# Layer 0: a second, narrower ring of g for the rows above and below; x loaded once a row; queries cast on VectorE

**Trace summary.** How to read it: one execution, slowest core, us unless ns; L and a number is a source line. 1 busy time by engine, 2 the same in 40 slices (tenths; PEclk the granted TensorE clock), 3 DMA queues, 4 the chain that set the end, 5 groups by cost and what they waited for, 6 DMA issues and landing times.

```text
span 5814.9 us, 184085 instructions
## 1 busy us (share of the span) xinstructions
PE 5401.6 (93%) x76678; PEld 3885.0 (67%) x77246; DVE 4724.6 (81%) x9870; ACT 3476.9 (60%) x6699; POOL 2924.2 (50%) x3129
## 2 busy tenths in 40 slices
PE   4999999999999997899999999999999999999999
PEld 3666667667666665566666666666666666666666
DVE  2677667767776777799999999899899899889898
ACT  1666666666666665456656656656556556556556
POOL 1444434444443444356555556556556556555555
PEclk9999999999999999899999999999999999999999
DMA  5454554544545552100100100100100100100000
GB/s 124 103 111 103 106 107 108 115 102 107 113 103 106 111 115 72 59 12 12 45 12 12 45 12 14 45 12 12 45 12 12 45 12 14 45 12 12 12 12 14
DMA packets 608088, 326.71 MB, mean 56 GB/s; under 512 B 571707, under 2 KB 573161, under 8 KB 602985
## 3 DMA queue, kind: packets, MB, share of 16 engines
q1 hardware_dynamic: 607273, 314.98, 22.7%
HBM read 206.63 MB, written 108.28 MB: 54 GB/s over the span
## 4 chain that ended last, share of the span: by engine, by line
PE 32%; DVE 26%; issue 1%; ACT 1%; DMA 0%; SPq 0%; POOL 0%; POOLq 0%; ACTq 0%
DVE part_max L1427 15%; PE o_ps L1179 8%; PE st_ps L1164 7%; PE mx_ps L1136 5%; PE st_ps L1162 4%; DVE probs_low L1026 4%; PE mx_ps L1143 2%; PE m_ps L1127 2%; DVE y_sb L1453 2%; DVE y_hl L1459 2%; PE m_ps L1192 1%; PE m_ps L1158 1%; DVE o_sb L1449 1%; DVE o_sb L1444 1%; PE m_ps L1193 1%
## 5 line engine op out<-in xcount | busy, mean ns | idle before, releaser
L1026 POOL TENSOR_TENSOR probs_low<-probs 128x512 f16<-128x512 f32 x1728 | 1830.7, 1066 | 1437.0 <-ACT probs L1327 1415.9
L1327 ACT ACTIVATE probs<-st_ps 128x512 f32<-128x512 f32 x2592 | 1522.6, 594 | 880.3 <-PE st_ps L1164 859.8
L1427 DVE TENSOR_REDUCE part_max<-mx_ps 128x1 f32<-128x512 f32 (+1 forms) x2900 | 1670.6, 624 | 50.6 <-PE mx_ps L1136 44.4
L1164 PE MATMUL st_ps<-q_hl,k_hi 128*128 128x512 f32 x2592 | 1515.3, 585 | 1.5 <-DVE q_mx L1437 1.5
L1179 PE MATMUL o_ps<-v_t,probs 128*128 128x129 f16 x10368 | 1329.2, 223 | 2.6 <-DVE o_sb L1449 2.3
L1179 PEld LDWEIGHTS o_ps<-v_t,probs 128*128 128x128 bf16 x10368 | 930.1, 98 | 519.1 <-issue 357.5
L1179 PE MATMUL o_ps<-v_t,probs_low 128*128 128x65 f16 x10368 | 1028.3, 194 | 0.0
L840 POOL TENSOR_TENSOR probs_low<-probs 128x400 f16<-128x400 f32 x576 | 491.7, 854 | 952.6 <-ACT probs L675 952.6
L1136 PE MATMUL mx_ps<-k_hi,q_hl 128*128 128x512 f32 (+1 forms) x2720 | 888.9, 383 | 26.7 <-DVE part_max L1427 26.0
L1179 PEld LDWEIGHTS o_ps<-v_t,probs_low 128*128 128x128 f16 x10368 | 860.9, 99 | 43.1 <-issue 43.1
L1026 DVE TENSOR_TENSOR probs_low<-probs 128x512 f16<-128x512 f32 x864 | 812.5, 940 | 86.0 <-ACT probs L1327 81.5
(11 more groups left out here) (161 smaller groups left out, 8434.3 us busy)
## 6 DMA issues: line engine op xcount, KB each, us to landing
g_far<-layer_g SPq DMA_DIRECT2D x96, 720.0 KB, 6.8
x_lead<-in_x_dram SPq DMA_DIRECT2D x96, 384.0 KB, 6.0
x_row<-in_x_dram SPq DMA_DIRECT2D x96, 384.0 KB, 5.2
layer_out<-z_row SPq DMA_DIRECT2D x96, 384.0 KB, 6.7
x_sb<-layer_out SPq DMA_DIRECT2D x32, 1152.0 KB, 9.2
out_dram<-res SPq DMA_DIRECT2D x144, 256.0 KB, 2.0
layer_g<-g_parts SPq DMA_DIRECT2D x96, 288.0 KB, 2.6
gr_win<-rgb_fields_padded SPq DMA_DIRECT2D x480, 33.5 KB
```

The source lines that it names most:

```text
L1026: eng.tensor_tensor(probs_low[:, kt % RING_P, :], probs[:, kt % RING_P, :], prob_high(kt), ALU.subtract).then_inc(done, 1)
L1164: pe.matmul(st_ps[:, kt % 2, :], k_hi[:, kt * P:(kt + 1) * P], q_hl[:, u, :], start=False, stop=True).then_inc(st_done, 1)
L1327: act.activation(probs[:, kt % RING_P, :], st_ps[:, kt % 2, :], ACT.Exp).then_inc(exp_done, 1)
L1427: dve.tensor_reduce(part_max[:, part:part + 1], mx_ps[:, at % MX, 0:min(SUB, KEYS - part % SUBS * SUB)], AX.X, ALU.max).then_inc(mx_reduce ...
```

**Old kernel.**

| what | value |
|---|---|
| median of three runs | 5,800.75 us |
| the profiled execution's own time, its span | 5,817.06 us, 5,814.9 us |
| layer 0, about | from the start to 2,330 us |
| the stretch looked at, 1000 to 1960 us | 254 tiles, 42.3 rows, 22.7 us a row |
| DMA busy in that stretch | 0.51, 109 GB/s |
| a query cast on ScalarE (L641), mean | 575 ns, two a row |
| mask and maximum on VectorE (L756), mean | 571 ns, one a tile |
| copy to p_t_low on VectorE (L764), mean | 477 ns, one a tile |
| copy to p_t on ScalarE (L680), mean | 671 ns, one a tile |

**Computes.**

```python
g  = neighborhoods(conv1x1(x, g_w, g_b))          # 64 channels, 17 taps, 8 frames
th = neighborhoods(conv1x1(x, theta_w, theta_b))
ph = conv1x1(x, phi_w, phi_b)                     # the queries
attn = softmax(einsum('pfc,pck->pfk', ph, th))    # k runs over 8 frames x 17 taps
y = einsum('pfk,pkc->pfc', attn, g)
out = conv1x1(y, W_w, W_b) + rgb_branch + x
```

**Modification.** The rows at distance 3 and the middle row (far) keep 10 columns a strip. The rows above and below (near) keep 6 columns, 48 keys each; both lie in one block of 96 keys, in a ring of their own (g_near), which is loaded from HBM two rows ahead. A tile has 240 + 96 = 336 keys in 4 blocks instead of 400 in 5. x is loaded once a row, five rows ahead, into a ring of seven which all its readers share. The queries' bias and cast (q_all) go from ScalarE to VectorE; ScalarE keeps b_all. Several rings have two slots instead of three.

```diff
-        g_far = sb("g_far", [KB, RING, TILES * NSTRIPS, GP * CI], BF16)
+        g_far = sb("g_far", [FAR, GF, TILES * NSTRIPS, GP * CI], BF16)
+        g_near = sb("g_near", [KB, 2, TILES * NSTRIPS, GP * CI], BF16)
...
-        x_lead = sb("x_lead", [P, R3, F, WIDTH])
-        x_row = sb("x_row", [P, R3, F, WIDTH])
+        x_rows = sb("x_rows", [P, XR, F, WIDTH])
...
+            def load_near(t):
+                keys = g_dram[t, 2:PW, :, :].rearrange("x f k -> (x f) k")
+                sp.dma_start(g_near[near_half(t) * NEAR:(near_half(t) + 1) * NEAR, t % 2, :, :],
+                             windows(keys, NEAR, TILES * NSTRIPS, STRIP)).then_inc(near_loaded[t % 2], 16)
...
+            for r in range(HEIGHT):
+                if r + AHEAD < HEIGHT:
+                    if r >= 2:
+                        sp.wait_ge(z_ready, r * 2 - 2)
+                    load_x(r + AHEAD)
+                if r >= 2:
                     sp.wait_ge(z_ready, r * 2 - 2)
...
+                if r + 1 < HEIGHT:
+                    if r >= 2:
+                        sp.wait_ge(pv_done, (r - 1) * TILES)
+                    load_window(r + 1)
+                if r + 2 < HEIGHT:
+                    if r >= 1:
+                        sp.wait_ge(pv_done, r * TILES)
+                    load_near(r + 2)
+                if r + LEAD < HEIGHT:
+                    store_g(r + LEAD)
+                    load_far(r + LEAD)
...
+                pieces = ((0, 3 * FAR, slice(a, a + 7, 3), 0, FAR_COLS),
+                          (3 * FAR, NKEYS, near_slots(r), 2, NEAR_COLS))
+                for at, end, slots, skip, width in pieces:
                     for j in range(NSTRIPS):
                         c0 = ct * TILE_COLS + j * STRIP_COLS
-                        mm = pe.matmul(s_ps[j * STRIP:(j + 1) * STRIP, ct % 2, at * KB:(at + n) * KB],
...
+                        mm = pe.matmul(s_ps[j * STRIP:(j + 1) * STRIP, ct % 2, at:end],
...
-                for k, slot in enumerate(block_slots(u)):
+                for k in range(BLOCKS):
                     for p, parts in ((p_t, GP), (p_t_low, GP - 1)):
                         for j in range(NSTRIPS):
...
+                            if k < 3:
+                                keys, g = FAR, g_far[:, far_slots(r)[k] % GF, at, 0:parts * CI]
+                            else:
+                                keys, g = KB, g_near[:, (r + 1) % 2, at, 0:parts * CI]
...
-                act.activation(q_all[0:CI, slot, :, h * HF:(h + 1) * HF],
-                               bank[0:CI, 0:HALF].rearrange("p (f c) -> p c f", f=HF),
-                               ACT.Identity, bias=B_PH[0:CI]).then_inc(ph_ready, 1)
...
+            def take_q(h, r, bank):
+                dve.wait_ge(ph_done, r * 2 + h + 1)
+                dve.tensor_scalar(q_all[0:CI, r % R2, :, h * HF:(h + 1) * HF],
+                                  bank[0:CI, 0:HALF].rearrange("p (f c) -> p c f", f=HF), B_PH[0:CI], None,
+                                  ALU.add).then_inc(q_ready, 1)
...
+                    if ct in (3, 4) and ahead:
+                        take_q(ct - 3, r + 1, (mc_ps, mb_ps)[ct - 3])
```

More of the change, by code:

```diff
@@ L174, in layer0 @@
     NSTRIPS = P // STRIP
-    BLOCKS = TAPROWS
-    KB = STRIP_KEYS
-    NKEYS = BLOCKS * KB
+    FAR, NEAR = FAR_COLS * F, NEAR_COLS * F
+    KB = 2 * NEAR
+    NKEYS = 3 * FAR + KB
+    BLOCKS = 4
     RK = TAPROWS * WIN
     LEAD = 4
+    AHEAD = 5
     HF = F // 2
@@ L250, in layer0 @@
         w_ready = sem("w_ready0")
-        lead_loaded = [sem(f"lead_loaded{u}") for u in range(R3)]
-        row_loaded = [sem(f"row_loaded{u}") for u in range(R3)]
+        x_loaded = [sem(f"x_loaded0{u}") for u in range(XR)]
         win_loaded = [sem(f"win_loaded{u}") for u in range(R3)]
-        g_loaded = [sem(f"g_loaded{u}") for u in range(R3)]
+        far_loaded = [sem(f"far_loaded{u}") for u in range(R2)]
+        near_loaded = [sem(f"near_loaded{u}") for u in range(R2)]
         th_done = sem("th_done")
@@ L285, in layer0, with times, near_half @@
         z_ready = sem("z_ready0")
-        stored = [sem(f"stored0{u}") for u in range(R3)]
+        stored = [sem(f"stored0{u}") for u in range(R2)]
         WIN_DMAS = TAPROWS
         NCONST = 20
-        def ring3(it, row, dmas=1):
-            return it * (RING // R3 * 16 * dmas) + 16 * dmas * (row // R3 + 1)
+        def times(row, ring, dmas=1):
+            return 16 * dmas * (row // ring + 1)
         def high(tensor):
             return tensor.bitcast(BF16).rearrange("p (n half) -> p n half", half=2)[:, :, 1]
-        def rows_loop(eng, step):
-            for r in range(HEIGHT):
-                step(r, r, 0, r)
+        def near_half(row):
+            return row // 2 % 2
         block = ctx.enter_context(nc.Block())
@@ L349, in _ @@
             sp.dma_start(rgb_mask[:, :], rgb_mask_dram).then_inc(consts, 16)
[L350 to L354, removed]
+            for t in range(AHEAD):
+                load_x(t)
+            load_window(0)
             sp.wait_ge(zeroed, 1)
             for x0 in (0, 3 + WIDTH):
-                for r0, n in ((0, KB), (KB, HEIGHT - KB)):
+                for r0, n in ((0, FAR), (FAR, HEIGHT - FAR)):
@@ L390, in _ @@
-            rows_loop(sp, step)
+                load_far(t)
+                if t == 1:
+                    sp.wait_ge(zeroed, 2)
+                    for n in range(2):
+                        load_near(n)
+            for r in range(HEIGHT):
[4 more added lines that the diff above has]
+                if r >= 2:
+                    sp.wait_ge(z_ready, r * 2 - 2)
+                    sp.dma_start(x1_dram[:, :, r - 2:r - 1, :].rearrange("f c r w -> c f (r w)"),
+                                 z_row[:, r % R2, :, :]).then_inc(stored[r % R2], 16)
+                if r + 1 < HEIGHT:
[9 more added lines that the diff above has]
+                    load_far(r + LEAD)
@@ L393, in _ @@
                 sp.dma_start(x1_dram[:, :, r:r + 1, :].rearrange("f c r w -> c f (r w)"),
-                             z_row[:, r % R3, :, :]).then_inc(stored[r % R3], 16)
-            for u in range(R3):
-                sp.wait_ge(stored[u], 16 * (HEIGHT // R3 + 1))
+                             z_row[:, r % R2, :, :]).then_inc(stored[r % R2], 16)
+            for u in range(R2):
+                sp.wait_ge(stored[u], times(HEIGHT - 1, R2))
         @block.tensor
@@ L442, in _, with near_slots @@
             conv_ph(1, 0, mb_ps)
[L444 to L458, removed]
+            def near_slots(r):
+                a, b = ((r - 1) % TH, (r + 1) % TH) if near_half(r - 1) == 0 else ((r + 1) % TH, (r - 1) % TH)
+                return slice(a, b + 1, b - a) if a < b else slice(a, b - 1 if b > 0 else None, b - a)
@@ L459, in scores, with far_slots @@
+            def far_slots(r):
+                return sorted((r + d for d in (-3, 0, 3)), key=lambda row: row % TH)
+            def scores(ct, r):
+                a = r % 3
+                pieces = ((0, 3 * FAR, slice(a, a + 7, 3), 0, FAR_COLS),
+                          (3 * FAR, NKEYS, near_slots(r), 2, NEAR_COLS))
+                for at, end, slots, skip, width in pieces:
                     for j in range(NSTRIPS):
                         c0 = ct * TILE_COLS + j * STRIP_COLS
-                        mm = pe.matmul(s_ps[j * STRIP:(j + 1) * STRIP, ct % 2, at * KB:(at + n) * KB],
-                                       q_all[:, u % R3, c0:c0 + STRIP_COLS, :].rearrange("p c f -> p (c f)"),
-                                       th[:, slots, c0:c0 + STRIP_COLS + 6, :].rearrange("p s c f -> p s (c f)"),
+                        mm = pe.matmul(s_ps[j * STRIP:(j + 1) * STRIP, ct % 2, at:end],
+                                       q_all[:, r % R2, c0:c0 + STRIP_COLS, :].rearrange("p c f -> p (c f)"),
+                                       th[:, slots, c0 + skip:c0 + skip + width, :].rearrange("p s c f -> p s (c f)"),
@@ L511, in job_y, with job_x @@
                     conv_out()
-            def job_x(r, rb, it, ct, r_st):
-                more = r_st is None or r_st + LEAD < HEIGHT
-                ahead = r_st != HEIGHT - 1
-                lead, row = (rb + LEAD) % R3, (rb + 1) % R3
+            def job_x(r, ct):
+                more = r + LEAD < HEIGHT
+                ahead = r + 1 < HEIGHT
                 if more and ct == 0:
-                    pe.wait_ge(ph_ready, r * 2 + 2)
-                    pe.wait_ge(lead_loaded[lead], ring3(it, rb + LEAD))
-                    conv_g(lead)
+                    pe.wait_ge(b_ready, r * 2 + 2)
+                    pe.wait_ge(q_ready, r * 2 + 2)
+                    pe.wait_ge(x_loaded[(r + LEAD) % XR], times(r + LEAD, XR))
+                    conv_g(r + LEAD)
                 if more and ct == 1:
-                    pe.wait_ge(ph_ready, r * 2 + 1)
-                    conv_th(0, lead, mc_ps)
+                    conv_th(0, r + LEAD, mc_ps)
                 if more and ct == 2:
```

(177 more changed lines are left out.)

185 lines of the change are left out of this document (72 added, 113 removed).

**Outcome.** Change in run time: -5.7%.

The changed kernel takes 5,473.03 us (median of four runs, 5,470.59 to 5,474.35), the kernel before in the same comparison 5,804.69 us (5,792.41 to 5,818.28): 331.7 us less, a ratio of 0.943 with a 95% interval of 0.941 to 0.945. The profiled execution has a span of 5,471.1 us.

The account below looks back on a forecast made before the run. The prediction took TensorE's own work and its few waits to bound layer 0, with layer 1 untouched. Savings of 120 and 213 us, together 333, less 40 us of new waits, gave 5,505 us, range 5,430 to 5,600.

Parts of the forecast that it names:

- a wait for x that goes: Layer 0, TensorE's wait for the x row of g: load issued about a row earlier, 96 rows x 1.25 = 120 us saved.
- a narrower block of keys: Layer 0, TensorE's work shrinks by a block: 0.37 us a tile, 576 tiles, 213 us saved.
- new waits: Layer 0, chain of mask, exp and copy to p_t shortened less than TensorE's tile: about 0.4 us a row, 40 us lost.
- The work per tile, 0.37 us: TensorE's saving a tile: scores 0.11 us, one block of values 0.14, two transposes of about 0.06 each.
- It stays near 16 us in a row: VectorE's work: two query casts of about 0.6 us each against narrower masks and copies; row shrinks to about 19.3 us.
- Traffic stays about equal: DMA traffic in total: the near load replaces the second load of x.
- The strongest way to the other side: Second ring's load delays g store and far load; TensorE waits over 4 us a row: 5,860 us; slower 0.04.

**Why the prediction was right, and where it was not.**

The prediction was 5,505 us, 5,430 to 5,600; the kernel takes 5,473.03 us, so the direction and the range hold. It added up a wait for x that goes, 120 us, and a narrower block of keys, 213 us, less 40 us of new waits. Measured, the first is 188 us and the second, new waits included, 145 in place of 173. One term was 68 us too small and the other 28 too large; that these partly cancel is luck.

*The main cause.* A load of x was issued too late, and TensorE stood waiting for it once a row. With that load alone issued one row earlier in the old kernel, and nothing else changed, the kernel took 5,618.57 us in place of 5,806.19: 188 of the 332 us. The other part is the narrower block of keys: the changed kernel with 400 keys put back took 5,618.4 us, so going from 400 to 336 keys brings 145 us.

*The step that failed: "the wait should vanish: 96 rows x 1.25 = 120 us".* The wait did vanish, and it was 125 us in all. The term was mis-sized: it measured 188. What was left out is what a wait costs beside itself. After one of 1.55 us in the old kernel, TensorE's granted clock went from 1.00 to 0.50 (from 2.4 to 1.2 GHz) for 3 to 4 us while the engine was fully busy, and a tile's scores took 1.50 us in place of 0.88. Summed over the 70 rows from 300 to 1900 us, the old kernel lost 49.5 us in this way, 0.71 us a row; the kernel with the early load lost none. The Trainium skill, page "TensorE: Matmul & The Clock Gate", section "What's actually happening", says that the gate is set "based on how busy the PE has been recently"; the trace agrees, with the clock at 0.50 after the wait and 1.00 in all four 400 us slices of the kernel without it.

A second cost is 0.2 us at each wait, because the matmuls before and after it no longer overlap: in rows at full clock TensorE is busy for 20.27 us in the old kernel and 20.06 in the one with the early load. Wait 1.34, clock 0.71 and lost overlap 0.21 make the 2.26 us by which a row became shorter. Times the 88 waits of the layer that is 199 us, and in the traces layer 0 ends 198 us earlier (2,122.1 us in place of 2,320.0); the medians are 188 apart. The reverse shows the same: with x loaded four rows ahead in place of five, the changed kernel took 5,695.46 us, 222 us more; a row took 2.1 us more, 1.27 of it wait and 0.89 clock. The sign of it was in the row that the prediction quoted for TensorE's busy time, a mean clock of 0.97, and it was passed over.

*Why the load was late.* All loads go out by one queue in program order. Before, the x row for g was issued behind another load that waits for the output of the row before. In the trace of the old kernel it goes out at 1410.16 us, right behind that other load, and TensorE's convolution of g starts at 1416.53 after waiting 0.85 us for it:

```profile
1409.67 0.39 SPq L312 DMA_DIRECT2D x_row<-in_x_dram  x1
1410.16 0.53 SPq L308 DMA_DIRECT2D x_lead<-in_x_dram  x1
...
1416.53 1.54 PE L418 MATMUL mb_ps<-w_g,x_lead 128*96 128x64 f32 x16 [0.85 <-DMA x_lead<-in_x_dram]
```

Such a load takes 6.0 us to land (median), and that is about the time it is given. By the program, the slot it goes into was read for the last time more than two rows earlier. So neither the ring of seven nor the single load was needed for this part: the old rings of three, with the load issued a row earlier, gave the same 188 us as all of the change but the keys.

*The work per tile, 0.37 us.* This was nearly right: a tile of 128 queries during which TensorE has no convolution to do went from 2.31 to 1.96 us. But 0.35 x 576 = 200 us became 145. TensorE's idle time rose from 0.54 us a row with 400 keys to 0.85 with 336, and its clock lost 0.14 us a row where it had lost none. The prediction had 40 us for this, 0.4 us a row of new waits for the chain of mask, exp and copy to p_t (the turned probabilities). The sum of 0.31 and 0.14 is near that, but the mechanism is right only in part: the wait for p_t grew by 0.13 us a row, and the rest is idle time without a cause in the profile, and clock. The Trainium skill, page "TensorE: Matmul & The Clock Gate", section "Back-to-back issue gap", gives 134 cycles for a matmul of 128 columns by itself, by estimate 56 ns at 2.4 GHz, and about 81 ns in a stream with weight loads. In the trace a set of four transposes takes 0.26 us from its start to the next, 65 ns each, between the two figures. The sum goes by the trace.

*VectorE.* "It stays near 16 us in a row" holds: 1,127.9 us over 70 rows before and 1,355.9 us over 84.2 after, 16.1 us both times. Its share is wider (70% to 85%), but of TensorE's waits from 1000 to 1960 us only 1.6 us are for VectorE's copy to p_t_low. How much of the wait for ScalarE's copy to p_t goes back to a later mask on VectorE, no run separates. Moving the queries to VectorE was worth 53 us: with the cast put back on ScalarE the changed kernel took 5,526.46 us, the first scores of a row waited 0.54 us for it, and the wait for p_t fell from 0.59 to 0.34 us a row. With 400 keys no such gain is seen: the old kernel with the early load, which casts on ScalarE, and the changed kernel with 400 keys, which casts on VectorE, took the same (5,618.57 and 5,618.4 us), and in neither does TensorE wait for the cast queries (q_all). These two differ in the loads of x as well, so the cast alone is not shown there.

*DMA.* "Traffic stays about equal" holds: 326.71 MB before, 330.58 MB after. The strongest way to the other side, that the load of the second ring would hold up the store of g and the far load, did not come about: the near load lands in 4.8 us, the far load in 6.1 (6.8 before), and no wait on either is among TensorE's.

*Left open.* Why one wait is followed by half clock and another is not: after 1.45 us (at 1117 us) the clock went to 0.50, after 1.99 us (at 593 us) it did not. And the idle time put down to "issue", waits of TensorE for nothing that the profile shows: some 21 us of the 1,600 from 300 to 1900 us in the changed kernel and 6 before. The DMA engines are busier there (0.66 against 0.51), but no run separates this.

**What to carry to other kernels.**

Price a wait of TensorE by three terms: the wait, the overlap of matmuls that it breaks, and the clock after it. Look at the granted clock slice by slice behind many such waits, not one, since not each of them is followed by half clock. When a load is late, look first at what stands ahead of it in its queue: issuing it earlier into the ring that is there may do what a larger ring was built for. When a change shortens the bounding engine's tile, what another engine does once a row can become a wait that was not one before; there it matters on which engine it stands.

**What was not expected of the hardware.**

After a wait of 1.55 us in the old kernel the granted clock was at half, 1.2 in place of 2.4 GHz, for 3 to 4 us; after one of 1.9 us (at 803 us) for more than six; after one of 0.85 us in a neighbouring row it was not, and after one of 1.99 us (at 593 us) it was not either. From 300 to 1900 us the half clock cost more than half of what the waits themselves did: 49.5 against 93.7 us.
